# Layer 1: native pair of group 3 split through GpSimd, a layer-0 product on VectorE, row numbers one chunk ahead

**Profiler page.** How to read it: one execution, slowest core, us unless ns; L and a number is a source line. 1 busy time by engine, 2 the same in 40 slices (tenths; PEclk the granted TensorE clock), 3 DMA queues, 4 the chain that set the end, 5 groups by cost and what they waited for, 6 DMA issues and landing times.

```text
span 645.8 us, 7691 instructions
## 1 busy us (share of the span) xinstructions
PE 602.6 (93%) x1949; PEld 368.9 (57%) x1949; DVE 543.7 (84%) x495; ACT 300.2 (46%) x347; POOL 494.4 (77%) x331
## 2 busy tenths in 40 slices
PE   0665999999999999999999999999999999999998
PEld 0222655556565666666566656566666666665553
DVE  0443987997989899998999899989999899989882
ACT  0312454544545463635455454536364554544433
POOL 6765798998989897989889898989898974902120
PEclk9985999999999999999999999999999999999999
DMA  7679598896977869696969889796969596947500
GB/s 229 153 183 259 171 258 228 193 243 151 241 209 207 248 162 259 149 249 156 261 143 247 203 206 245 169 255 156 258 150 251 155 251 177 214 112 178 147 1 0
DMA packets 101717, 124.75 MB, mean 193 GB/s; under 512 B 41531, under 2 KB 44475, under 8 KB 101446
## 3 DMA queue, kind: packets, MB, share of 16 engines
q1 hardware_dynamic: 96582, 123.29, 73.0%
q0 software_dynamic: 5120, 1.29, 1.8%
HBM read 121.55 MB, written 2.98 MB: 193 GB/s over the span
## 4 chain that ended last, share of the span: by engine, by line
PE 75%; POOL 14%; issue 4%; DMA 2%; SPq 2%; DVE 1%; ACT 1%; POOLq 0%; ACTq 0%
PE acc L709 35%; PE acc L685 28%; PE acc L670 10%; POOL emb L412 7%; POOL hl L257 3%; POOL z L249 3%; POOL hlb L430 2%; DMA xrep<-xT 1%; PE zs L781 1%; SPq L320 1%; DMA emb<-table,rows_sb 1%; SPq L342 1%; PE zs L729 1%; DVE zs L507 1%; DVE zf L507 1%
## 5 line engine op out<-in xcount | busy, mean ns | idle before, releaser
L685 PE MATMUL acc<-hl,w_sb 128*128 128x512 f32 x640 | 237.7, 493 | 1.7 <-ACT hl L829 1.7
L507 DVE TENSOR_TENSOR zf<-xrep,h 128x1024 f32<-128x1024 f32 x160 | 194.2, 1214 | 48.1 <-ACT h L799 30.7
L412 POOL DMA_INDIRECT emb<-table,rows_sb x160 | 165.3, 1033 | 55.4 <-issue 41.4
L829 ACT CAST hl<-zs 128x1024 fp32r<-128x1024 f32 x112 | 113.6, 1014 | 175.8 <-DVE zs L507 134.8
L685 PEld LDWEIGHTS acc<-hl,w_sb 128*128 128x128 f32 x640 | 121.3, 190 | 95.4 <-issue 63.7
L709 PE MATMUL acc<-zf,w1f_sb 128*128 128x512 f32 x320 | 155.7, 610 | 13.8 <-DVE zf L507 13.8
L430 POOL TENSOR_TENSOR hlb<-zb,hlb 128x1024 fp32r<-128x1024 f32 x48 | 114.1, 2377 | 53.6 <-ACT hlb L822 53.4
L709 PE MATMUL acc<-zf,w2f_sb 128*128 128x512 f32 x320 | 151.0, 594 | 1.7 <-DVE zf L507 1.5
L535 DVE TENSOR_TENSOR hl<-zs,hl 128x1024 fp32r<-128x1024 f32 x112 | 136.6, 1220 | 8.5 <-ACT hl L829 8.2
L507 DVE TENSOR_TENSOR zs<-xrep,h 128x1024 f32<-128x1024 f32 x112 | 136.9, 1222 | 0.0
L257 POOL TENSOR_TENSOR hl<-z,hl 117x1024 fp32r<-117x1024 f32 (+1 forms) x57 | 120.6, 2119 | 3.0 <-ACT hl L811 2.8
(11 more groups left out here) (41 smaller groups left out, 147.2 us busy)
## 6 DMA issues: line engine op xcount, KB each, us to landing
xrep<-xT SPq DMA_DIRECT2D x304, 256.0 KB, 5.2
xb<-xT SPq DMA_DIRECT2D x112, 234.0 KB
xrep<-xT SPq DMA_DIRECT2D x32, 128.0 KB
xa<-xT SPq DMA_DIRECT2D x16, 234.0 KB
emb<-table,rows_sb POOLq DMA_INDIRECT x160, 5.2
xT<-emb SPq DMA_DIRECT2D x16, 72.0 KB, 2.3
pre_dram<-xrep SPq DMA_DIRECT2D x1, 1024.0 KB, 6.5
xrep<-pre_dram SPq DMA_DIRECT2D x1, 1024.0 KB, 9.4
```

What stands on the lines that cost most here:

```text
L412: pool.indirect_dma_start(out=emb[0:n, q, g, :], out_offset=None, in_=table, in_offset=bass.IndirectOffsetOnAxis(ap=rows_sb[0:n, q, g:g + ...
L507: dve.tensor_tensor(dst, in0, h_of[layer][:].unsqueeze(1).to_broadcast([P, H, CN]), ALU.mult).then_inc(made, 1)
L685: mm = pe.matmul(bank[:], w[:, part_w, g, u, :], parts[:, part_z, u, :], start=False, stop=(stop and u == H - 1))
L829: act.copy(hl[:, made[0] % HL_RING, 0], zs[:, made[0] % 2]).then_inc(hi_made, 1)
```

**Starting point.**

| what | before |
|---|---|
| time, median of 3 runs | 647.32 us (646.72 to 647.33) |
| the profiled execution's own time | 647.63 us |
| its span | 645.8 us |
| TensorE matmul busy | 602.6 us, 93% |
| VectorE busy | 543.7 us, 84% |
| GpSimd busy | 494.4 us, 77% |
| ScalarE busy | 300.2 us, 46% |
| mean granted TensorE clock | 0.984 |

**Reference program.**

```python
for i, (W, b) in enumerate(zip(Ws, bs)):
    L = W.shape[-1]                      # 128
    Fk = h.shape[1]                      # 39, 64, 64
    Wr = W.reshape(F0, Fk, L)
    z = jnp.einsum('bfd,bgd->bfgd', x, h)
    cur = jax.nn.relu(jnp.einsum('bfgd,fgl->bld', z, Wr) + b[None, :, None])
    if i != n - 1:
        h = cur[:, :L // 2]
        direct = cur[:, L // 2:]
...
h = jnp.concatenate([z, dense_ctx], axis=1)
h = jnp.maximum(h @ W_top1 + b_top1, 0.0)
h = jnp.maximum(h @ W_top2 + b_top2, 0.0)
y = h @ W_top3
```

**Change tried.** Layer 1 keeps native pairs in groups 0, 1, 2 and 4 only. The native pair of group 3 becomes a second split pair, with its product in `zb` and its low half by GpSimd in `hlb`; TensorE takes GpSimd's first split pair of layer 1 ahead of group 3 and the new one last. GpSimd's work for the new low half stands between the gathers. Product 1 of layer 0 moves from GpSimd to VectorE, ahead of layer 2. GpSimd adds up row numbers a chunk ahead, behind its gathers, and those of the first three chunks in one instruction. Slots of `zf`, counts of semaphores and the weight tile `w1_sb` (one more group) follow; those lines are left out.

```diff
-BY_POOL = {1: (1,), 2: (1, 3)}
-POOLS = sum(len(g) for g in BY_POOL.values())
-SPLITS = 2 * NG1 - POOLS
+FLOATS = {1: (0, 1, 2, 4), 2: (0, 1, 2, 3, 4)}
+BY_DVE = {1: (0, 2, 3, 4), 2: (0, 2, 4)}
+BY_POOL = {1: (1, 3), 2: (1, 3)}
+EXTRA = (1, 3)
+NATIVES, SPLITS, POOLS = (sum(len(g) for g in kind.values()) for kind in (FLOATS, BY_DVE, BY_POOL))
+ZF_SLOTS = (0, 1, 2, 3) * 3 + (0, 1, 2) * 2
...
+            def make_rows(i, q):
+
+                if not known(i, 1):
+
+                    pool.wait_ge(gathered[q], i * (NG * 16))
+                pool.tensor_tensor(rows_sb[:, q, :], ids_sb[:, bass.ds((i * 2 + q) * NG, NG)],
+                                   bases_sb[:], ALU.add).then_inc(rows_ready, 1)
...
-                pool.tensor_tensor(rows_sb[:, q, :], ids_sb[:, bass.ds((i * 2 + q) * NG, NG)],
-                                   bases_sb[:], ALU.add).then_inc(rows_ready, 1)
-                pool.wait_ge(rows_ready, i * 2 + (q + 1))
                 pool.sem_inc(gathers_begun, 1)
 
-            def gather(q, gathers):
+                pool.wait_ge(rows_ready, 1 if known(i * 2 + q, 0, 1, 2) else i * 2 + (q - 1))
...
+                if k == 2:
+
+                    pool.wait_ge(z0_made, c * (K0 - 1) + 1)
...
                     if not known(c, 1):
                         rest_b(1, c, 1)
                     if gathers:
-                        gather(1 - q, range(3, NG))
+                        gather(1 - q, range(3, 7))
+                    rest_b(1, c, 3)
+                    if gathers:
+                        gather(1 - q, range(7, NG))
+                        if not known(c, CHUNKS - 4):
+                            make_rows(i + 2, q)
...
                         if not last:
-                            product(c + 2, 1)
                             rest0(pool, c + 2, 0)
                         rest_b(2, c, 1)
                         if not last:
...
+            def pool_products(layer, c, q, g):
+                at = pool_group(layer, c, g)
+                if not known(at, 0):
+
+                    dve.wait_ge(lob_made, at)
+                half = 1 - split_half(g) if (layer, g) == EXTRA else split_half(g)
+                products(zb[:], layer, c, q, g, half, zb_made)
 
...
-                    if layer == 2 and g == NG1 - 1:
+                    last = layer == 2 and g == NG1 - 1
+                    if g in FLOATS[layer] and not last:
+                        float_products(layer, c, q, g)
+                    if g in BY_DVE[layer]:
                         split_products(layer, c, q, g)
+                    if g in BY_POOL[layer]:
+                        pool_products(layer, c, q, g)
+                    if last:
                         float_products(layer, c, q, g)
-                    else:
-                        float_products(layer, c, q, g)
-                        split_products(layer, c, q, g)
                     if waiting is not None:
-                        group_rest(layer, c, waiting, 0 if g in BY_POOL[layer] else 1)
+                        group_rest(layer, c, waiting, 1 if g in BY_DVE[layer] else 0)
                         waiting = None
-                    if g not in BY_POOL[layer]:
+                    if g in BY_DVE[layer]:
                         waiting = g
...
-                            dve.wait_ge(lo0_made, c * K0 + 3)
+                            dve.wait_ge(lo0_made, (c + 1) * K0)
                             dve.wait_ge(x0_loaded, (c + 3) * ((1 + T0) * 16))
                             product0(dve, 0, z0[:, 0])
+                            product0(dve, 1, z0[:, 1])
...
-                    if g == (NG1 - 1 if layer == 1 else 3):
+                    if g == 3:
                         pool_passes(1)
 
-                    pe.wait_ge(zf_made, group(layer, c, g) + 1)
-                    slot = next(zf_slots)
-                    for u in range(H):
-                        mm = pe.matmul(bank[:], wf[:, g, u, :], zf[:, slot, u, :],
-                                       start=(g == 0 and u == 0), stop=False)
-                    mm.then_inc(zf_free, 1)
-                    if g not in BY_POOL[layer]:
+                    if g in FLOATS[layer]:
+
+                        pe.wait_ge(zf_made, group(layer, c, g) + 1)
+                        for u in range(H):
+                            mm = pe.matmul(bank[:], wf[:, g, u, :], zf[:, ZF_SLOTS[zf_place(layer, q, g)], u, :],
+                                           start=(g == 0 and u == 0), stop=False)
+                        mm.then_inc(zf_free, 1)
+                    if g in BY_DVE[layer]:
...
-                        rest_pass(waiting, 0 if g in BY_POOL[layer] else 1)
+                        rest_pass(waiting, 1 if g in BY_DVE[layer] else 0)
                         waiting = None
-                    if g not in BY_POOL[layer]:
+                    if g in BY_DVE[layer]:
                         waiting = g
-                rest_pass(waiting, 0, stop=(layer == 1))
-                if layer == 2:
-                    pool_passes(3, stop=True)
+                rest_pass(waiting, 0)
+                pool_passes(3, stop=True)
```

More of the change, by code:

```diff
@@ L87, in build @@
         rows_sb = sb("rows_sb", [P, 2, NG], I32)
+        rows_first = sb("rows_first", [P, 3, NG], I32)
         emb = sb("emb", [P, 2, NG, D])
@@ L95, in build @@
         z0 = sb("z0", [R0, 2, H, CN])
-        hl0 = sb("hl0", [R0, K0, 2, H, CN], F32R)
+        hl0 = sb("hl0", [R0, T0, 2, CN], F32R)
         zb = sb("zb", [P, H, CN])
@@ L99, in build @@
         w0_sb = sb("w0_sb", [R0, 2, T0, L], F32R)
-        w1_sb = sb("w1_sb", [P, 2, NG1, H, L], F32R)
+        w1_sb = sb("w1_sb", [P, 2, NG1 + 1, H, L], F32R)
         w2_sb = sb("w2_sb", [P, 2, NG1, H, L], F32R)
@@ L115, in build @@
         NW = NG1 * H * L
-        w1_in_sb = zf_flat[:, 0:NW]
-        w2_in_sb = zf_flat[:, NW:2 * NW]
-        w0f = zf_flat[0:R0, 2 * NW:2 * NW + T0 * L]
+        NW1 = NW + H * L
+        w1_in_sb = zf_flat[:, 0:NW1]
+        w2_in_sb = zf_flat[:, NW1:NW1 + NW]
+        w0f = zf_flat[0:R0, NW1 + NW:NW1 + NW + T0 * L]
         w0_in1 = z0[:, 1].rearrange("p h n -> p (h n)")[:, 0:T0 * L]
@@ L199, in build, with listed, zf_place, zf_reuse @@
         block = ctx.enter_context(nc.Block())
+        def listed(kind, layer, g):
+            return (len(kind[1]) if layer == 2 else 0) + sum(1 for b in kind[layer] if b < g)
         def group(layer, c, g):
-            return c * (2 * NG1) + ((layer - 1) * NG1 + g)
-        def pools_before(layer, g):
-            return (len(BY_POOL[1]) if layer == 2 else 0) + sum(1 for b in BY_POOL[layer] if b < g)
+            return c * NATIVES + listed(FLOATS, layer, g)
         def split_group(layer, c, g):
-            return c * SPLITS + ((layer - 1) * NG1 + g - pools_before(layer, g))
+            return c * SPLITS + listed(BY_DVE, layer, g)
         def pool_group(layer, c, g):
-            return c * POOLS + pools_before(layer, g)
+            return c * POOLS + listed(BY_POOL, layer, g)
+        def zf_place(layer, q, g):
+            return q * NATIVES + listed(FLOATS, layer, g)
+        def zf_reuse(place):
+            back = 1
+            while ZF_SLOTS[place - back] != ZF_SLOTS[place]:
+                back += 1
+            return min(back, C_RING)
         def over_pairs(eng, pair):
@@ L256, in rest0 @@
             eng.wait_ge(hi0_made, (c - 1) * K0 + (k + 1))
-            eng.tensor_tensor(hl0[:, k, 1, 0:n, :], z0[:, k % 2, 0:n, :], hl0[:, k, 0, 0:n, :].bitcast(F32),
+            eng.tensor_tensor(hl0[:, H * k:H * k + n, 1, :], z0[:, k % 2, 0:n, :],
+                              hl0[:, H * k:H * k + n, 0, :].bitcast(F32),
                               ALU.subtract).then_inc(lo0_made, 1)
@@ L402, in begin_gather, with gather @@
                     pool.wait_ge(xT_written[q], i * (3 * 16))
-                pool.tensor_tensor(rows_sb[:, q, :], ids_sb[:, bass.ds((i * 2 + q) * NG, NG)],
-                                   bases_sb[:], ALU.add).then_inc(rows_ready, 1)
-                pool.wait_ge(rows_ready, i * 2 + (q + 1))
                 pool.sem_inc(gathers_begun, 1)
-            def gather(q, gathers):
+                pool.wait_ge(rows_ready, 1 if known(i * 2 + q, 0, 1, 2) else i * 2 + (q - 1))
+                pool.sem_inc(gathers_begun, 1)
+            def gather(q, gathers, rows=None):
+                rows = rows_sb[:, q, :] if rows is None else rows
                 for g in gathers:
@@ L413, in gather @@
                         out=emb[0:n, q, g, :], out_offset=None, in_=table,
-                        in_offset=bass.IndirectOffsetOnAxis(ap=rows_sb[0:n, q, g:g + 1], axis=0),
+                        in_offset=bass.IndirectOffsetOnAxis(ap=rows[0:n, g:g + 1], axis=0),
                     ).then_inc(gathered[q], 16)
@@ L432, in _ @@
             pool.wait_ge(ids_in, 32)
+            pool.tensor_tensor(rows_first[:], ids_sb[:, 0:3 * NG].rearrange("p (c g) -> p c g", g=NG),
```

(46 more changed lines are left out.)

**Estimate beforehand.** GpSimd's late low halves of layer 1 were taken to delay TensorE: 647.3 us plus 18 for twelve chunks with gathers, minus 2 for the other four and the start, near 663 us; range 648 to 674.

**Outcome.** Slower: a run takes 5.2% more time than it did.

The changed kernel takes 680.86 us, median of 4 runs (680.40 to 681.53), beside 647.33 us before: a ratio of 1.0517, 95% interval 1.0500 to 1.0533. The profiled execution has a span of 679.4 us instead of 645.8.

A forecast was written before the change was run, and what follows sets the result against it.

The forecast's parts named there:

- A gapless TensorE would gain 0.35 us a chunk: Layer 1: a native pair of 1.72 us gives way to 1.37, saving 0.35 us per chunk if TensorE finds operands ready.
- GpSimd can't start its second low half of layer 2 sooner, and runs unbroken from there to the first of layer 1: GpSimd's queue, steady chunk: at most 0.3 us left at the start; first low half of layer 1 ends at 356.3, not 357.03.
- the saved wait for row numbers: GpSimd's idle time before gathers: 0.9 us per chunk is mostly the wait for row numbers; 0.7 counted as saved.
- The 0.2 us counted as room in front: GpSimd's second low half of layer 2: GpSimd can come 0.2 us earlier, counted in the 1.5 us more per chunk.
- TensorE then waits 0.9 us for the first low half: Layer 1, steady chunk: TensorE wants the first low half at 355.4, before its end at 356.3, a wait of 0.9 us.
- The second low half is what ends layer 1, and VectorE's second `zb` product leads to about the same end: Behind four gathers it ends at 363.7; TensorE wants it at 362.4; either way layer 1 ends near 365.0, not 363.27.
- the counted way: The path through GpSimd's second low half of layer 1, started about 361.3 behind four gathers, to layer 1's end near 365.0.
- Chunks 1 and 2 behave like the steady ones: All twelve chunks with gathers among these orders were counted at 1.5 us more each, +18 us.
- The start brings 0.7 us: The start of the kernel was counted as giving back about 0.7 us.
- VectorE has room for one more layer-0 product: VectorE ahead of layer 2: the added product fits into its wait for h, 1.9 us per chunk.

**Why the prediction was right in its direction and wrong in its size.**

663 us were forecast, and 680.9 were measured. The main cause of the slowdown is where GpSimd's low halves stand in its queue, not how much work there is. With the first low half of layer 1 moved ahead of the gathers, all work kept, the kernel took 655.7 instead of 680.9 us; with the second one of chunk 1 moved too, 649.6. The kernel before the change took 648.1 us beside these two.

- *A gapless TensorE would gain 0.35 us a chunk.* Right in size: the stretches without gathers went from 35.39 to 35.10 us, and so did the steady ones once the first low half stood ahead of the gathers. That gain is small beside what the waits cost.
- *GpSimd can't start its second low half of layer 2 sooner, and runs unbroken from there to the first of layer 1.* Right: it waited 0.15 to 0.36 us for ScalarE's cast at that place, and reached the first low half 11.14 us later, where 11.07 had been worked out and 11.77 were measured before the change. So the saved wait for row numbers was there, 0.6 us. The 0.2 us counted as room in front was there as well: that low half starts 2.70 us after the TensorE pass that frees `hlb` (366.60 against 363.90), where it had been 2.87 (342.87 against 340.00).
- *TensorE then waits 0.9 us for the first low half.* Right: 0.84.
- *The second low half is what ends layer 1, and VectorE's second `zb` product leads to about the same end.* Wrong in this step. The second low half starts nearly as forecast, 7.29 us after the first where 7.4 had been worked out, but it ends nothing: a wait of 1.3 us for it was counted, and TensorE took it without one. The way by VectorE's queue is later. VectorE stood still 2.29 us for the `zb` buffer, which the first low half empties, and TensorE then waited 0.39 us for a product of VectorE and 0.26 for a cast of ScalarE. Layer 0 started 8.97 us after TensorE took the first low half. That the counted way gave nearly as much, 8.7, is luck. A steady chunk grew by 2.1 us and not by 1.5. With only two gathers ahead of the second low half, which then came 2.0 us sooner behind the first (5.26 instead of 7.29), a chunk still took 37.48 us, against 37.50. With VectorE's second `zb` product moved behind its last ones of layer 1 besides, a chunk took 37.56, since ScalarE's queue then held back what VectorE's had before. In all three orders layer 0 starts 8.95 to 9.01 us after TensorE takes the first low half, where the matmuls need some 7.5. With the first low half ahead of the gathers a chunk takes 35.1 us. The trigger is thus shown, the late first low half; which of the queues behind it binds changes with the order of the instructions. Ten steady chunks cost 21.1 us where 15 were counted.
- *Chunks 1 and 2 behave like the steady ones.* The largest miss: 3 us were counted, 11.8 came. Chunks 0 and 1 have an order of their own in GpSimd, written out in the code, and it was not walked through. In chunk 1 seven gathers in a row stood ahead of the second low half, and TensorE waited 6.29 us. With that half ahead of the gathers the kernel was 7.7 us faster, 5.7 of them in this stretch and the next. Layer 2 of chunk 0 took 2.2 us more, behind a wait of 2.05 us for a low half that stands behind ten gathers.
- *The start brings 0.7 us.* The first layer-0 block came 1.5 us later. Kernels with the same order up to there had it between 71.3 and 73.6 us, and the kernel before at 71.9, so nothing is read from it.
- *VectorE has room for one more layer-0 product.* Right: with the native pair back and that product kept on VectorE the kernel took 648.9 us, not to be told from the 648.1 before the change.

By these stretches the sum fell short by 17.6 us: 8.8 in chunks 1 and 2, 6.1 in the ten steady chunks, 2.5 up to the first layer-0 block, where a gain of 1.05 had been counted, and 0.2 behind the last gathers.

The Trainium skill, "GPSIMD Engine Reference", section "Key points", says that VectorE is about twice as fast at elementwise work. The trace agrees: a low half of the same shape takes 2379 ns on GpSimd and 1220 on VectorE.

The Trainium skill, "PSUM — Partial Sum Buffer", section "Engine vs sequencer instructions", calls the queues of ScalarE, VectorE and GpSimd strictly first in, first out. The trace agrees for VectorE: a product waited until 342.67 for its buffer, 2.29 us, and the low half behind it in the queue, whose cast had ended at 340.35, started at 343.81 and did not pass it.

What stays open: of the loss in the stretch with layer 1 of chunk 1, about 6.9 us remained with both orders mended (45.85 against 38.98 us). With the second low half of chunk 1 moved alone, the order there is the same and 3.6 us remained; in the kernel with both moved TensorE's granted clock was half behind two waits there, and in the other one full, and the same matmuls took 2.6 us longer. In the 3.6 us are a wait of 2.04 us for a low half behind ten gathers (0.41 before) and one of 2.08 for a cast behind a product of VectorE that waited for a transfer (1.00 before). What an order would give that frees VectorE's and ScalarE's queues in the steady chunks stays open as well.

**What to carry to other kernels.**

A transfer that an engine has to issue, or any long work in an in-order queue, delays whatever stands behind it: here seven gathers ahead of one low half made TensorE wait 6.29 us. Before work moves to such an engine, go through its queue item by item and write down when each result is wanted, for the steady chunk and for the first ones apart. Where a single buffer passes between three engines, a late hand-over stops the queue of the engine that refills it, and with it products that other engines need; here VectorE stood still for 2.29 us a chunk. Take the latest of all the ways to the end, not the one that is easiest to add up. Here the place of two low halves in one queue decided some 30 of 33.5 us: in the chunks whose order was changed, the traces of the changed kernel and of the one with both moved differ by 29.55 us.

**What the hardware showed that was not expected.**

A wait can cost more than its length. After 6.29 us without a matmul TensorE's mean granted clock was 0.63 over the next 7 us, six matmuls took 2.73 instead of 1.37 us and the 21 of layer 0 took 5.55 instead of 4.8: some 2.1 us on top. The waits of 0.84 us in the steady chunks left the clock at full speed (1.00 from 340 to 350 us).

The length of the wait alone does not tell which comes. Five kernels with the same order up to there waited 2.02 to 2.05 us at one place, the low half behind ten gathers in layer 2 of chunk 0. In three of them TensorE then ran at half its clock (0.50 in a window of 3 us behind the wait, which is 1.2 GHz): with the first low half early, with two gathers between the low halves, and with both orders mended. In the changed kernel and with chunk 1 alone mended the clock stayed at 1.00, and the six matmuls behind the wait took 1.5 us instead of 2.3 to 2.7.
